# Three score buffers and three tiles a round, with blocks of 256 query rows, in a transformer block on eight cores

## The diff under test

- A block has 256 rows instead of 512. It is cut into half tiles of 256 score columns per head; two half tiles make one tile of the old size (544 tiles in all, as before), and a tile may span two blocks.
- Scores have three buffers (6 banks). A round has three tiles, and scores wait for the exponential three tiles back.
- Units have one bank during attention. Before and after attention the third score buffer's two banks serve as further unit banks.
- The products of a block go to one bank (260 of its 512 words); the transposed block goes to another part of the same bank, right after the last product of the following block, instead of being a unit.
- `Plan` keeps a clock in its own units to interleave units and products, and to order VectorE's work. The probabilities have nine slots instead of eight; the number of output rows projected within attention stays 7.

```diff
-    SIZE = dict(K=8, Q=8, V=8, W=8, Y=24, O=1, T=2)
+    SIZE = dict(K=8, Q=8, q=4, V=8, W=8, Y=24, T=2)
+    SCORES, PRODUCTS, CHANGE, EXP, MASK, EVICT, DIVIDE = 1, 0.55, 0.5, 4.6, 1.3, 5, 6
     def __init__(self):
-        self.tiles = []
-        self.blocks = []
-        self.block_tiles = []
-        self.block_of = []
+        self.halves = []
+        self.block_end = []
+        self.masked = {}
+        for p in range(NPAIR):
+            for t in range(8):
+                c = 4 * t
+                own = [[(kc, 0, 256)] for kc in range(c + 2)] + [[(c + 2, 0, 128), (c + 3, 128, 128)]]
+                for i, pieces in enumerate(own):
+                    if i >= c:
+                        self.masked.setdefault(len(self.halves) // 2, len(self.masked))
+                    self.halves.append((p, t, pieces, i))
+                self.block_end.append(len(self.halves) - 1)
+        n = len(self.halves)
+        self.tiles = [(h, h + 1) for h in range(0, n, 2)]
         self.units = []
         self.unit_no = {}
+        self.bank = []
+        self.before = []
+        self.last_in = [None] * 3
         self.pe = []
         self.act = []
         self.dve = []
-        self.next_out = 0
-        self.masked = {}
-        for p in range(NPAIR):
-            for t in range(4):
-                c = 8 * t
-                own = [[(kc, 0, 512)] for kc in range(c + 2)]
-                own += [[(c + 2, 0, 384), (c + 6, 384, 128)], [(c + 3, 0, 384), (c + 7, 384, 128)],
-                        [(c + 4, 0, 256), (c + 5, 256, 256)]]
-                first = len(self.tiles)
-                for i, pieces in enumerate(own):
-                    if i >= c:
-                        self.masked[len(self.tiles)] = len(self.masked)
-                    self.tiles.append((p, t, pieces, i))
-                    self.block_of.append(len(self.blocks))
-                self.blocks.append((p, t))
-                self.block_tiles.append(range(first, len(self.tiles)))
         self.waves = [(i, half) for half in range(2) for i in range(4)]
         self.waves += [(i, half) for i in range(4, 2 * NHC) for half in range(2)]
-        self._first_units()
+        for i, u in enumerate((('K', 0, 0), ('V', 0, 0), ('V', 0, 1), ('q', 0, 0),
+                               ('K', 0, 1), ('q', 0, 1), ('V', 0, 2), ('V', 0, 3))):
+            self._unit(*u, bank=i % 3)
         self._attention()
         self._network()
...
     def _attention(self):
         n = len(self.tiles)
         shares = self._shares()
         norms = {}
+        todo = []
+        clock = act = 0
+        exp_end = {}
+        exp_ready = {}
+        bank_free = o_free = 0
         ready = []
-        for g in range(0, n, 2):
-            for m in (g, g + 1):
+        for g in range(0, n, 3):
+            here = [m for m in range(g, g + 3) if m < n]
+            for m in here:
+                clock = max(clock, exp_end.get(m - 3, 0)) + self.SCORES
+                act = exp_end[m] = max(act, clock) + self.EXP
                 self.pe.append(('S', m))
                 self.act.append(('X', m))
-            self.act.extend(('R', qt) for qt in norms.get(g - 2, ()))
-            for m in (g - 1, g):
+                exp_ready[m] = act + 1
                 if m in self.masked:
-                    self.dve.append(('M', m))
-            self.dve.extend(('N', qt) for qt in norms.get(g - 4, ()))
-            ready += range(max(g - 2, 0), g)
-            starts = [i for i, m in enumerate(ready) if i and self.tiles[m][3] == 0]
-            if starts:
-                for m in ready[:starts[0]]:
-                    self._products(m)
-                ready = ready[starts[0]:]
-            here = shares.get(g, ())
-            for u, first, last in here:
-                if first == 0:
-                    self._new(*u)
-                no = self.unit_no[u]
-                self.pe.append(('U', (no, first, last)))
-                if last == self.SIZE[u[0]]:
-                    self.dve.append(('E', no))
-                    if u[0] == 'W' and u[2] == 1:
-                        norms.setdefault(g, []).append(u[1])
-            if starts and sum(last - first for _, first, last in here) < 6:
-                continue
-            for m in ready:
-                self._products(m)
-            ready = []
-        assert not ready
-        self.dve.append(('M', n - 1))
-        self.late = [qt for g in sorted(norms) for qt in norms[g] if g >= n - 4]
-        self.late_r = [qt for g in sorted(norms) for qt in norms[g] if g >= n - 2]
-    def _products(self, m):
-        self.pe.append(('P', m))
-        own = self.block_tiles[self.block_of[m]]
-        if m >= own[-2]:
-            self.dve.append(('D', (self.block_of[m], m - own[-2])))
+                    todo.append((act, ('M', m)))
+                    exp_ready[m] += self.MASK * sum(len(self.halves[h][2])
+                                                    for h in self.tiles[m] if self.diagonal(h))
+            for qt in norms.get(g - 3, ()):
+                self.act.append(('R', qt))
+                todo.append((act + 3, ('N', qt)))
+            clock += self.CHANGE
+            for m in range(max(g - 3, 0), g):
+                ready += self.tiles[m]
+            queue = list(shares.get(g, ()))
+            while queue or ready:
+                may_u = queue and (queue[0][1] > 0 or clock >= bank_free)
+                p_time = 0
+                if ready:
+                    p_time = exp_ready[ready[0] // 2]
+                    if self.halves[ready[0]][3] == 0:
+                        p_time = max(p_time, o_free)
+                may_p = ready and clock >= p_time
+                border = any(self.halves[h][3] == 0 for h in ready[1:])
+                if not may_u and not may_p:
+                    if not queue and self.halves[ready[0]][3] == 0 and g < n - 3:
+                        break
+                    clock = min(([bank_free] if queue else []) + ([p_time] if ready else []))
+                elif may_u and not (may_p and border):
+                    u, first, last = queue.pop(0)
+                    if first == 0:
+                        self._new(*u)
+                    no = self.unit_no[u]
+                    self.pe.append(('U', (no, first, last)))
+                    clock += last - first
+                    if last == self.SIZE[u[0]]:
+                        todo.append((clock, ('E', no)))
+                        bank_free = clock + self.EVICT
+                        if u[0] == 'W' and u[2] == 1:
+                            norms.setdefault(g, []).append(u[1])
+                else:
+                    h = ready.pop(0)
+                    block = self._products(h)
+                    clock += self.PRODUCTS
+                    if block is not None:
+                        todo.append((clock, ('D', block)))
+                        o_free = clock + self.DIVIDE
+            clock += self.CHANGE
+        self.late_p = ready + [h for m in here for h in self.tiles[m]]
+        self.dve += [what for _, what in sorted(todo, key=lambda x: x[0])]
+        done = {what for what in self.dve if what[0] == 'N'}
+        self.late = [qt for g in sorted(norms) for qt in norms[g] if ('N', qt) not in done]
+    def diagonal(self, h):
+        return self.halves[h][3] >= 4 * self.halves[h][1]
+    def _products(self, h):
+        self.pe.append(('P', h))
+        if h not in self.block_end:
+            return None
+        block = self.block_end.index(h)
+        if block:
+            self.pe.append(('O', block - 1))
+        return block
...
+            for t in range(8):
+                units.append((step(p - 1) + 3, step(p, t), ('K', p, t)))
+                if t % 2 == 0:
+                    units.append((step(p - 1) + 3, step(p, t), ('Q', p, t // 2)))
         for a in range(1, 4):
             for i in range(16):
-                units.append((68 * (2 * a - 2) + 2 if a > 1 else 0,
-                              self.block_tiles[8 * a + i // 4][0] // 2 * 2 + 2, ('V', a, i)))
-        self._spread(out, sorted(units, key=lambda x: x[1]), range(38, 486, 2))
-        self._spread(out, [], range(486, 488, 2))
-        self._spread(out, [(0, 544, u) for u in rows(range(7))], range(488, 544, 2))
-        assert self.next_out == 31
+                units.append((step(2 * a - 2) + 9 if a > 1 else 0, step(2 * a, i // 2) + 3, ('V', a, i)))
+        self._spread(out, sorted(units, key=lambda x: x[1]), range(54, 489, 3))
+        rows = []
+        for qt in range(NROWS):
+            rows += [('W', qt, 0), ('W', qt, 1)]
+            if qt:
+                rows.append(('T', qt - 1))
+        self._spread(out, [(0, len(self.tiles) + 1, u) for u in rows], range(489, len(self.tiles), 3))
         return out
     def _spread(self, out, units, steps):
         left = sum(self.SIZE[x[2][0]] for x in units)
         now, done = None, 0
+        due = 0
         for i, g in enumerate(steps):
             here = out[g] = []
```

(231 more changed lines are left out.)

97 lines of the change are left out of this document (47 added, 50 removed), and 10 rows, old and new, of the table out.

## The computation

```python
# x: (4, 4096, 1024), 16 heads of 64, hidden width 3072
Q, K = x @ Wq + bq, x @ Wk + bk
V    = x @ Wv + bv
w = softmax(where(causal, Q @ K.T / 8, -inf))
x = layernorm(x + (w @ V) @ Wo + bo)
gate, up = x @ (w_gate/127).T, x @ (w_up/127).T
y = layernorm(x + (silu(gate) * up) @ (w_down/127).T)
```

## Where the time went without the edit

| quantity | value |
|---|---|
| time, median of 3 runs | 1229.86 us (1229.79 to 1230.93) |
| the profiled execution: its time, and the span of its slowest core | 1229.79 us, 1228.0 us |
| busy, slowest core: TensorE matmul, ScalarE, VectorE | 1186.8 us (97%), 628.3 us (51%), 408.8 us (33%) |
| score matmuls (L576) | 189.5 us busy, idle before 14.7 us |
| products with V at L602 | 180.2 us busy in 4352 matmuls of 65 columns |
| exponential of one tile (L666) | 544 times, mean 1022 ns |
| adding the bias to a projection of K from PSUM (L687) | mean 748 ns |
| granted TensorE clock | full speed in all 40 slices |

### Profiler output for the unedited kernel

The page is one execution under the profiler, slowest core; times in us unless marked ns, Lnnn a source line. Parts: engine busy times, 40 slices in busy tenths (PEclk is TensorE's granted clock), DMA queues, the critical chain, the costliest instruction groups (busy, mean ns, idle before and its releaser), DMA issues.

```text
span 1228.0 us, 26832 instructions; the slowest of 8 cores (1226.5 to 1228.0 us)
## 1 busy us (share of the span) xinstructions
PE 1186.8 (97%) x10240; PEld 644.8 (53%) x10240; DVE 408.8 (33%) x880; ACT 628.3 (51%) x727; POOL 89.2 (7%) x157
## 2 busy tenths in 40 slices
PE   5999999999999999999999999999999999999997
PEld 2665566655666656666555544444444444444443
DVE  1332433324324233242345665212133322221333
ACT  0478888888888888888878544111100111111000
POOL 4000000000000000000030111111100011110000
PEclk9999999999999999999999999999999999999999
DMA  9941100021000001043488768544421154542011
GB/s 135 155 74 19 19 2 2 2 36 19 2 2 3 19 1 19 2 70 93 81 191 172 142 94 143 82 73 77 79 52 52 53 85 69 82 73 35 18 52 69
DMA packets 33833, 75.20 MB, mean 61 GB/s; under 512 B 3632, under 2 KB 11824, under 8 KB 32816
## 3 DMA queue, kind: packets, MB, share of 16 engines
q0 software_dynamic: 28384, 56.63, 29.4%
q1 hardware_dynamic: 5328, 16.86, 3.8%
HBM read 113.32 MB, written 8.39 MB: 99 GB/s over the span
## 4 chain that ended last, share of the span: by engine, by line
PE 87%; ACT 4%; issue 4%; DMA 3%; DVE 1%; POOL 1%; ACTq 0%; DVEq 0%; POOLq 0%
PE ps_u L561 13%; PE ps_s L628 13%; PE ps_s L622 13%; PE ps_s L576 12%; PE ps_o L602 9%; PE ps_u L516 9%; PE ps_u L500 8%; PE ps_u L507 4%; ACT PT L666 4%; PE ps_u L529 4%; DMA xT<-x 3%; PE ps_u L549 0%; POOL xT L440 0%; DVE y L725 0%; DVE st L712 0%
## 5 line engine op out<-in xcount | busy, mean ns | idle before, releaser
L666 ACT ACTIVATE PT<-ps_s 128x1024 bf16<-128x1024 f32 x544 | 526.4, 1022 | 123.3 <-PE ps_s L576 121.4
L576 PE MATMUL ps_s<-Q2T,K2T 64*128 64x512 bf16 (+3 forms) x1280 | 189.5, 349 | 14.7 <-ACT PT L666 13.1
L602 PEld LDWEIGHTS ps_o<-V,PT 128*128 128x128 bf16 x4352 | 168.9, 97 | 42.8 <-issue 6.7
L628 PE MATMUL ps_s<-x1T,wub 128*128 128x512 bf16 x768 | 181.4, 379 | 0.0
L622 PE MATMUL ps_s<-x1T,wgb 128*128 128x512 bf16 x768 | 181.4, 379 | 0.0
L602 PE MATMUL ps_o<-V,PT 128*128 128x65 bf16 x4352 | 180.2, 193 | 0.3 <-DVE PT L767 0.2
L679 ACT ACTIVATE gs<-ps_s 128x512 bf16<-128x512 f32 x96 | 57.3, 597 | 240.1 <-PE ps_s L622 239.9
L561 PE MATMUL ps_u<-wd_sb,hT 128*128 128x512 bf16 x768 | 166.1, 379 | 0.0
L788 DVE TENSOR_TENSOR hT<-ps_s,gs 128x512 bf16<-128x512 f32 x96 | 66.4, 691 | 248.6 <-PE ps_s L628 233.3
L500 PE MATMUL ps_u<-xT,wk_sb 128*128 128x512 bf16 x512 | 133.5, 384 | 14.7 <-DMA xT<-x 14.7
L516 PE MATMUL ps_u<-wv_sb,xT 128*128 128x256 bf16 x1024 | 132.6, 277 | 1.9 <-DMA wv_sb<-wv 1.9
(11 more groups left out here) (40 smaller groups left out, 481.8 us busy)
## 6 DMA issues: line engine op xcount, KB each, us to landing
wgb<-wg POOLq DMA_DIRECT2D x48, 256.0 KB, 4.6
wub<-wu POOLq DMA_DIRECT2D x48, 256.0 KB, 5.3
xq_sb<-bo SPq DMA_DIRECT2D x16, 512.0 KB, 8.3
xq_sb<-xq POOLq DMA_DIRECT2D x16, 512.0 KB, 10.8
y<-y SPq DMA_DIRECT2D x16, 512.0 KB, 2.6
xT<-x POOLq DMA_DIRECT2D x7, 1024.0 KB, 37.2
wd_sb<-wd POOLq DMA_DIRECT2D x6, 1024.0 KB, 16.1
wk_sb<-wk POOLq DMA_DIRECT2D x8, 256.0 KB, 4.9
```

The costliest lines, as they stand in the source:

```text
L576: inst = pe.matmul(ps_s[g % 2][:, h, c0:c0 + n], K2T[r, p % 2, kc * 128:(kc + 1) * 128], Q2T[r, p % 2, (t + 1) * 512 - n:(t + 1) * 512], s ...
L602: inst = pe.matmul(ps_o[qt // 2][:, qt % 2, h, :], PT[:, g % NSLOT, h, c0 + 128 * i:c0 + 128 * i + 128], V2[:, (p // 2) % 2, kc, 2 * (p % ...
L628: inst = pe.matmul(bank[:, 1, :], wub[:, i % 4, ec, :], x1T[:, ec, q1:q1 + 512], start=(ec == 0), stop=(ec == NEC - 1))
L666: act.activation(PT[:, no % NSLOT], ps_s[no % 2][:], AF.Exp, scale=SCALE).then_inc(sem_exp, 1)
```

## Measured

Faster: a run takes 1.8% less time than it did.

The changed kernel takes 1208.27 us (median of 4 runs, 1207.92 to 1208.88) against 1229.96 us: a ratio of 0.9823, with a 95% interval from 0.9806 to 0.984, or 21.7 us less. The profiled execution took 1208.1 us; the span of its slowest core (core 6) is 1206.6 us. The eight spans lie further apart than before: 1200.0 to 1206.6 us, where they were 1226.5 to 1228.0 us.

The account below looks back on a forecast made before the run. TensorE was taken to pace attention, losing time to score waits: 44 to 53 us removable with fewer changes, less 15 to 20 us given back, leaves about 31 us. Predicted 1199 us, between 1178 and 1226.

Parts of the forecast that it names:

- The waits of before: TensorE's scores in attention waiting for ScalarE's exponentials: 13.0 us visible, another 19 to 28 us hidden in busy stretches.
- I expect most of these waits to go: In attention, rounds of three tiles take TensorE about 3.4 us against three 0.97 us exponentials, so most score waits vanish.
- Changes between kinds of work: TensorE's switches in attention: estimated 0.13 us of each 2.22 us round, so 90 rounds fewer are worth 12 us.
- What was given back: Losses in attention from block ends, diagonal pieces and the single unit bank: 15 to 20 us together.
- divisions at block ends: 64 block ends instead of 32, each with a division the next block's products wait for: 10 to 15 us.
- small pieces on the diagonal: Attention's diagonal has twice as many 128-column pieces; a loss within the 15 to 20 us, not sized alone.
- evictions from the single unit bank: TensorE waits for evictions from the units' one bank unless products fill the gap; within the 15 to 20 us.
- 256-column scores: Attention's scores in 256-column pieces cost nothing extra: a six-matmul stretch took the same 0.54 us as whole tiles.
- The rival named for the slower side: Single unit and product banks stall TensorE 59 us against a gain of 44, ending at 1245 us; slower given 0.09.

## Afterwards

### Why the prediction was right, and where it was off

The forecast was 1199 us, from 1178 to 1226, faster; the kernel takes 1208.27 us, 21.7 us less than before, where 31 were forecast.

**The main cause of the gain**: two things of nearly the same size, both on TensorE, which sets the pace. The first is fewer edges, that is changes between the full array, which units and products use, and its two 64-row halves, which scores use. By the distances from one matmul's start to the next an edge costs 0.095 us, and a round has two; 182 rounds instead of 272 save 17.0 us (51.5 to 34.5 us in all). With the exponentials halved, so that nobody waits for them, going back to rounds of two cost the changed kernel 25.5 us (1188.51 to 1214.01 us), of which the trace puts 17.0 us on edges and 8.9 us on waits at units and blocks, most of them at the single bank of units. The second is shorter waits for exponentials, 37.4 to 19.9 us in the trace. Halving the exponentials bears the size out: it speeds up the kernel before by 35.0 us (to 1195.29 us) and the changed one by 19.8 us (to 1188.51 us), so the change took about 15 us off these waits. The third buffer can take nearly all of them: with three buffers and rounds of two the changed kernel had 1.0 us of them left (and none in the 100 of 204 middle rounds in which nothing else waited), yet took 1221.93 us, since edges and waits at the bank of units came to 17 us more each. No run changed the size of the blocks or the number of slots for probabilities by itself, so what these two gave or cost is not shown.

**The waits of before were sized rightly.** The forecast added 19 to 28 us of hidden waits to the 13.0 us that the list of waits shows, because the scores of two tiles took 0.73 instead of 0.54 us where the second tile's weight load came just after an exponential's end. 32 to 41 us was the sum; halving the exponentials gained 35.0 us.

**The step that failed: "I expect most of these waits to go".** Half stayed. The forecast took a mean round, 3.4 us on TensorE against 2.9 us on ScalarE (2.22 us for two tiles, its own row, gives 3.3 us for three), and a mean has no waits. But the plan gives most rounds either 8 matmuls of units or 4, and the mean hid this: one with 4 was over in 2.48 us, less than the 2.85 us of three exponentials. In six pairs of heads of core 3 there were 24 rounds with 4; in each of the 24 the scores of the next round took 0.27 us or more too long, against 0.12 us without a wait, and 0.62 us on average, while of 111 rounds with 8 only 5 passed 0.25 us. That is 12 us; the other 8 us fell in the first and the last pair of heads, nearly all behind rounds with 4 matmuls or none. Handing the units out in shares of 6 to 8 agrees: the waits fell to 2.5 us. It proves less than it seems, since most rounds then waited at the single banks, which helps ScalarE too; but where nothing else waited, rounds with 7 or 8 matmuls were followed by no wait, and those with 6 by 0.2 us. The forecast could have read this from the diff, which allows only the rest of a unit or 4.

**Changes between kinds of work were undersized**: 0.13 us a round was estimated, 12 us in all; it is 0.19 us, 17.0 us. The Trainium skill, page "TensorEngine Tiling (Array Packing)", section "Key Properties", says that changing the tiling mode drains TensorE. The trace agrees in so far as only edges between the full array and the scores' two 64-row halves cost something, 95 ns on each side, and those between units, products and transposes nothing; a drain itself is not seen in it. The page gives no time for it.

**What was given back.** Forecast were 15 to 20 us, named as divisions at block ends (10 to 15 us), small pieces on the diagonal and evictions from the single unit bank. In attention it was 9 us by the sums of start-to-start distances: 4.5 us of waits at units and blocks (9.6 to 14.1) and 4.2 us in the rest (560.4 to 564.6). That rest is not more work: the matmuls of attention, counted by kind at their undisturbed distances, come to 553 us in both kernels. With everything over 0.02 us counted as a wait, the same distances put all 9 us on waits at units and blocks. The divisions were the term that was too large: all waits before products together stay under 3 us in core 3. Another 4.2 us, in the slowest core, went where the forecast had nothing: the start of attention. The first Q unit had been moved ahead of the second block of K and waited 3.00 us for its weights, and behind that wait the granted clock was 0.55 between 28 and 31 us, so that the unit took 1.87 instead of about 1.04 us; with the old order restored the kernel takes 1205.29 us, 3.0 us less. So the terms erred in opposite ways: 19.9 us of waits stayed that should have gone, against 5 us more from edges and 4 to 5 us less given back. That the forecast came within 10 us owes something to this.

**256-column scores cost next to nothing extra**, as forecast: twelve such matmuls took 0.77 us from start to start, which is 6 x 0.107 us, an edge of 0.095 us and 0.03 us. The two heads' matmuls mostly start 3 to 4 ns apart and run together. This fits the Trainium skill, page "TensorE: Matmul & The Clock Gate", section "Why this matters for your kernels", which puts such starts at 4 ns or less.

**The rival named for the slower side** (single banks stall TensorE by 59 us, 1245 us) did not come true in this plan, but the mechanism is real: handing the units out evenly, so that one unit ends and the next begins within a round, made it 90.3 us of waits more, and 1280.03 us. So under this plan the short rounds and the waits at the single bank stand against each other; whether another plan escapes both was not tried.

### What to carry to other kernels

When a kernel alternates between the full array and its halves, count the edges and price them by start-to-start distances; the busy share shows neither them nor the short waits inside a burst. When work is handed out in rounds against another engine, compare the shortest round with that engine's time, not the mean one: in the six middle pairs of heads one round in six was short and kept 12 us, and nearly all of the 20 us that stayed fell behind short rounds. And a buffer moved from one use to another moves the wait too: before evening out the rounds, look for how long the bank that was given up stays shut after each use (here 0.75 us of copying, and over 1.6 us where the copy stands behind a division). And before a unit is moved ahead at the start, look for when its weights land: the wait was 3.00 us here, and the granted clock fell to half behind it.

### What the runs showed of the hardware that was not expected

- The cost of an edge is the same in the kernel before, the changed one and the changed one in rounds of two: 95 ns before the scores and 95 ns after (within 1 or 2 ns), whatever unit, transpose or product is on the other side.
- A product with V (128x65) repeats every 31 ns in a run, though each has a weight load of 128 columns that the profile gives as 98 ns (median): the loads overlap.
- A trace can lack records in a pattern: core 6 lacked 59 matmuls of K and 10 of the output rows, nearly all at the start of a unit's share, and its list of waits from 60 to 740 us then showed 6.3 us before the matmuls of K of idle time put down to "issue", where core 3, with all its records, has 0.2 us.
- TensorE's clock did not fall in every core behind the same wait: in the changed kernel all eight waited 2.45 to 3.42 us for Q's weights, and the granted clock fell to half in cores 2, 6 and 7 (waits of 2.85, 3.00 and 2.56 us), but not in core 4 (3.42 us).
